# Query and key rows by a scratch in DRAM, logarithm rows issued by ScalarE, and a floor in two pieces

### Which function is being tuned?

```python
mod = (silu(c) @ wmod)                       # six shifts, scales and gates a batch
ga, gb = (2 * (g >= 0) - 1) * max(abs(g), 0.25)
h = layernorm(x) * (1 + ca) + sa
q, k, v = split(h @ in_proj.T + bias)
scores = q @ k.T * SCALE + (key - query) * slope[head]
attn = max(softmax(where(causal, scores, -inf)), 1e-10)
x = x + ga * ((attn @ v) @ out_w.T + out_b)
h = layernorm(x) * (1 + cb) + sb
# the two best of 8 experts: low-rank additions to a shared gated network (704 wide)
x = x + gb * ffn(h)
```

### What does the change do?

Query and key parts are first written to a scratch tensor in DRAM and read back from it as rows: for the keys of an octet six transfers become one write and three reads, for the queries one write is added ahead of six reads. ScalarE issues the writes and reads of the first step's keys, SyncE the others. The parts' buffer comes free once the write has ended. The three logarithm rows of an octet go in one transfer, issued by ScalarE and no longer in three by SyncE. V is cleared by VectorE, not GpSimd; ScalarE issues the first load of wmod. Several weight loads move behind the first two steps' rows. The first scores stand ahead of the gates' broadcasts in the order. In the second halves the floor of 2,048 columns is taken in two pieces of 1,024. The timetable's aims are shifted.

```diff
-    FLOORS = ([(0, 1536, 2)], [(0, 1536, 2), (1536, 3584, 6)])
+    FLOORS = ([(0, 1536, 2)], [(0, 1536, 2), (1536, 2560, 4), (2560, 3584, 6)])
...
-        FIRST, PACE_A, FIRST_F, PACE_F, AHEAD = 24.3, (15.0, 25.2), 76.0, 9.72, 23.6
+        FIRST, PACE_A, FIRST_F, PACE_F, AHEAD = 26.8, (14.8, 25.2), 75.8, 9.57, 23.1
...
-            step("pe", "gwide", b, cost=0.86, aim=FIRST - 4 + b, after=[("grows",)], take=True)
+            step("pe", "gwide", b, cost=0.86, aim=FIRST + 10 + b, after=[("grows",), ("p1", 0, 8)], take=True)
...
+        scratch = nc.dram_tensor("qk_scratch", (NQK, 2, 3, P, HS), BF16, kind="Internal").ap()
...
         def rows_of_keys(queue, s, n, landed):
-            for row, part in enumerate(PARTS_K):
-                queue.dma_start(KA[row * DH:(row + 1) * DH, keys_of(s // 2, s % 2), n * HK:(n + 1) * HK, :],
-                                qk_p[:, KT + n, part, :]).then_inc(sem[f"{landed}_{n}"], 16)
+            for row, many in K_RUNS:
+                queue.dma_start(KA[row * DH:(row + many) * DH, keys_of(s // 2, s % 2), n * HK:(n + 1) * HK, :],
+                                scratch[KT + n, s % 2, 0:many].rearrange("c (d h) q -> (c d) h q", d=DH)).then_inc(sem[f"{landed}_{n}"], 16)
...
+                elif kind == "write":
+                    s, n = key
+                    need("qk_split", 2 * s + n + 1)
+                    need(f"rows_landed_{n}", rows_landed(s - 2))
+                    for t in PAIRS[n][:1 if s == 0 else 2]:
+                        sp.dma_start(scratch[t, s % 2].rearrange("c p q -> p c q"), qk_p[:, t]).then_inc(sem[f"parts_out_{n}"], 16)
                 elif kind == "regroup":
...
+                    sp.wait_ge(sem[f"parts_out_{n}"], 16 + 32 * s)
...
-                    for row, part in enumerate(PARTS_Q):
-                        sp.dma_start(QA[row * DH:(row + 1) * DH, s % 2, n * HK:(n + 1) * HK, :],
-                                     qk_p[:, n, part, :]).then_inc(sem[f"rows_landed_{n}"], 16)
+                    for row, many, part in Q_RUNS:
+                        for i in range(many):
+                            sp.dma_start(QA[(row + i) * DH:(row + i + 1) * DH, s % 2, heads, :],
+                                         scratch[n, s % 2, part].rearrange("(d h) q -> d h q", d=DH)).then_inc(sem[f"rows_landed_{n}"], 16)
...
-            nc.gpsimd.memset(V[:], 0.0).then_inc(sem["zero_done"], 1)
...
+            act.dma_start(wmod_s[:, :, 0:2 * D], wmod.rearrange("(k p) n -> p k n", p=P)[:, :, 0:2 * D]).then_inc(sem["wmod_in"], 16)
...
+                elif kind == "write_k":
+                    n, = key
+                    need("qk_split", n + 1)
+                    act.dma_start(scratch[KT + n, 0].rearrange("c p q -> p c q"), qk_p[:, KT + n]).then_inc(sem[f"keys_out_{n}"], 16)
                 elif kind == "regroup_k":
                     n, = key
-                    need("qk_split", n + 1)
+                    act.wait_ge(sem[f"keys_out_{n}"], 16)
                     rows_of_keys(act, 0, n, "first_keys_landed")
...
-                elif kind == "lrow":      # SyncE
-                    s, k = key
-                    need("lse_evac", octet(s, k))
-                    for i in range(3):
-                        sp.dma_start(QA[R_NORM + i:R_NORM + i + 1, s % 2, k * HK:(k + 1) * HK, :].rearrange("o h (i q) -> o (h i) q", q=P),
-                                     lse_t[i * LC:(i + 1) * LC, :]).then_inc(sem["lse_landed"], 16)
+                elif kind == "lrow":      # ScalarE
+                    s, k = key
+                    need("lse_evac", octet(s, k))
+                    act.dma_start(QA[R_NORM:R_NORM + 3, s % 2, k * HK:(k + 1) * HK, :], lse_t[:]).then_inc(sem["lse_landed"], 16)
...
+            nc.vector.memset(V[:], 0.0).then_inc(sem["v_zero"], 1)
```

More of the change, by code:

```diff
@@ L119, in adaln_block @@
     K_RUNS = ((0, 3), (3, 2), (5, 1))
-    PARTS_Q = [part for _, many, part in Q_RUNS for _ in range(many)]
-    PARTS_K = [part for _, many in K_RUNS for part in range(many)]
+    Q_DMAS = sum(many for _, many, _ in Q_RUNS)
     def p1_units(u, g):
@@ L165, in rows_landed @@
     def rows_landed(s):
-        return 16 * (len(PARTS_Q) * (s + 1) + len(PARTS_K) * s)
+        return 16 * (Q_DMAS * (s + 1) + len(K_RUNS) * s)
     def octet(s, k):
@@ L176, in timetable @@
     def timetable():
-        FIRST, PACE_A, FIRST_F, PACE_F, AHEAD = 24.3, (15.0, 25.2), 76.0, 9.72, 23.6
-        SHIFT = dict(down_t=19, share=10, p2=-4, h1T=7, down_o=14, lse=-6, hi=-4, xhat2=-1, max=-1, pickT=5, h2=1, lora0=1, u=12, lcopy=-2, log=19, v=4, v_sb=-4, x1=-1, pick=-1, gw1=2, split=16, um1=2, lora1=4, qk=-2, exp2=-9, g1=-2, t1=-4, att=-6, t0=-2, weigh=4, s1=-14, lrow=-16, mask=-4, floor=1, logit=-1, regroup=-2, write=8, gw0=4, top=3, exp1=1, xhat1=4)
+        FIRST, PACE_A, FIRST_F, PACE_F, AHEAD = 26.8, (14.8, 25.2), 75.8, 9.57, 23.1
+        SHIFT = dict(down_t=23, share=9, p2=-12, h1T=7, down_o=22, lse=-11, hi=-4, xhat2=7, max=1, pickT=3, h2=-7, lora0=1, u=12, lcopy=-2, log=19, v=4, v_sb=-4, x1=-5, pick=-1, gw1=2, split=14, um1=2, lora1=12, exp2=-17, g1=-2, att=-7, t0=-2, weigh=2, s1=-14, lrow=-15, mask=-12, floor=2, logit=-1, regroup=6, write=8, gw0=4, top=3, xhat1=3, s0=4, pv=1, lset=-8, floor_d=-4, h1=-7, b2=16, result=-4, zinv=-8)
         t = Timetable(8, SHIFT)
         step = t.step
-        t.arrivals = {("in", n): at for n, at in dict(x=4.5, x2=8.5, wqkv=12.5, wmod=7.2, wmod_rest=17.0, rows=14.0).items()}
+        t.arrivals = {("in", n): at for n, at in dict(x=3.7, x2=8.5, wqkv=12.9, wmod=7.2, wmod_rest=17.0, rows=14.0).items()}
         start = [FIRST]
@@ L186, in timetable @@
             start.append(start[-1] + PACE_A[o // 2 % 2])
-        step("pe", "mod", 0, cost=4.5, aim=0, after=[("in", "wmod")], take=True)
+        step("pe", "mod", 0, cost=3.6, aim=0, after=[("in", "wmod")], take=True)
         step("dve", "modt", 0, cost=0.4, aim=1, after=[("mod", 0)], gives=("mod", 0))
-        step("pe", "mod", 1, cost=3.6, aim=FIRST - 6, after=[("in", "wmod_rest")], take=True)
+        step("pe", "mod", 1, cost=2.0, aim=FIRST - 6, after=[("in", "wmod_rest"), ("h1T", 1)], take=True)
         step("dve", "modt", 1, cost=0.4, aim=FIRST - 5, after=[("mod", 1)], gives=("mod", 1))
@@ L194, in timetable @@
         step("dve", "slopes", cost=3.2, aim=12, after=[("modt", 0)])
-        step("pool", "slope_rows", cost=8.0, aim=14, after=[("slopes",)], lag=3.0)
-        step("sp", "load", 1, cost=1.5, aim=12, lag=6.0)
-        step("pool", "load", 2, cost=4.5, aim=FIRST + 1, after=[("regroup", 0, 1)], lag=4.0)
+        step("pool", "slope_rows", cost=7.2, aim=14, after=[("slopes",)], lag=3.0)
+        step("pool", "load", 2, cost=4.2, aim=FIRST + 1, after=[("lse", 0, 1)], lag=4.0)
         step("sp", "load", 3, cost=4.0, aim=FIRST + 12, after=[("regroup", 1, 1)], lag=10.0)
@@ L201, in timetable @@
         for b in range(B):
-            step("pe", "gwide", b, cost=0.86, aim=FIRST - 4 + b, after=[("grows",)], take=True)
-            step("act", "gates", b, cost=0.5, aim=FIRST - 4 + b, after=[("gwide", b)], gives=("gwide", b))
+            step("pe", "gwide", b, cost=0.86, aim=FIRST + 10 + b, after=[("grows",), ("p1", 0, 8)], take=True)
+            step("act", "gates", b, cost=0.5, aim=FIRST + 10 + b, after=[("gwide", b)], gives=("gwide", b))
         for n, (first, many) in enumerate(LN1_BLOCKS):
@@ L207, in timetable @@
             step("act", "seed1", n, cost=0.15, aim=aim, after=[("stat", n)])
-            step("dve", "rstd1", n, cost=1.7, aim=aim, after=[("seed1", n)])
+            step("dve", "rstd1", n, cost=1.7, aim=aim, after=[("seed1", n), n == 1 and ("modt", 0)])
         for s in range(NST):
@@ L221, in timetable @@
                 step("pe", "qk", s, n, cost=1.75, aim=ahead + n, after=[("h1", s), ("in", "wqkv")], take=True)
-                step("act", "hi", s, n, cost=0.75, aim=ahead + n, after=[("qk", s, n), s and ("regroup", s - 1, n), s == 1 and ("regroup_k", n)])
+                step("act", "hi", s, n, cost=0.75, aim=ahead + n, after=[("qk", s, n), s and ("write", s - 1, n), s == 1 and ("write_k", n)])
                 step("dve", "split", s, n, cost=1.8, aim=ahead + n, after=[("hi", s, n)], gives=("qk", s, n))
                 if s == 0:
-                    step("act", "regroup_k", n, cost=3.0, aim=ahead + n, after=[("split", s, n)], lag=3.0)
-                step("sp", "regroup", s, n, cost=3.0 if s == 0 else 6.0, aim=ahead + n, after=[("split", s, n), s > 1 and ("p2", s - 2, N2[u] * (n + 1) // 2 - 1)], lag=3.0)
+                    step("act", "write_k", n, cost=0.8, aim=ahead + n, after=[("split", s, n)], lag=2.5)
+                step("sp", "write", s, n, cost=0.8 if s == 0 else 1.6, aim=ahead + n, after=[("split", s, n), s == 1 and ("regroup", 0, 1), s > 1 and ("regroup", s - 2, n)], lag=2.5)
+                if s == 0:
+                    step("act", "regroup_k", n, cost=2.0, aim=ahead + n, after=[("write_k", n), n and ("regroup_k", 0)], lag=3.0)
```

(70 more changed lines are left out.)

### Where does the old version spend its time?

One profiled execution on the slowest core, in us unless ns is written; L12 is line 12 of the kernel. 1 busy time (PEld: TensorE's weight loads), 2 busy tenths in 40 slices (PEclk: granted clock), 3 DMA queues, 4 the chain that ended last, 5 costly groups with the idle time before them and its releaser, 6 DMA issues.

```text
span 556.4 us, 10465 instructions
## 1 busy us (share of the span) xinstructions
PE 505.6 (91%) x3376; PEld 381.1 (68%) x3376; DVE 409.6 (74%) x1317; ACT 309.7 (56%) x936; POOL 283.5 (51%) x548
## 2 busy tenths in 40 slices
PE   3885678989989998999999899998999999999996
PEld 2652236757767686777777677775786788788884
DVE  6649577986688798878978995898978554745443
ACT  2139796438557677783786578576686612212110
POOL 8528351644456555465754446665545534434442
PEclk9987576979989999999999899999999999999999
DMA  8786530220021002113000130220000000000000
GB/s 245 150 100 111 192 109 2 59 57 1 25 66 27 21 3 75 39 26 92 21 3 0 47 90 3 58 60 1 20 3 2 2 0 20 1 20 0 2 19 20
DMA packets 39095, 24.91 MB, mean 45 GB/s; under 512 B 6272, under 2 KB 37760, under 8 KB 39040
## 3 DMA queue, kind: packets, MB, share of 16 engines
q1 hardware_dynamic: 35872, 21.30, 15.0%
q0 software_dynamic: 1440, 2.16, 1.5%
q10 hardware_dynamic: 1728, 0.79, 1.3%
HBM read 9.22 MB, written 2.10 MB: 20 GB/s over the span
## 4 chain that ended last, share of the span: by engine, by line
PE 51%; DVE 23%; ACT 7%; SPq 6%; issue 5%; POOL 3%; DMA 3%; ACTq 1%; POOLq 0%; DVEq 0%
PE ps L1179 9%; PE ps L1192 9%; PE ps L1102 6%; PE ps L1212 5%; DVE ps L875 5%; PE ps L1081 4%; PE ps L1204 3%; PE ps L1036 3%; PE ps L1205 3%; ACT prob L710 3%; ACT ps L688 2%; SPq L456 2%; PE ps L1124 2%; SPq L503 2%; PE ps L1063 2%
## 5 line engine op out<-in xcount | busy, mean ns | idle before, releaser
L688 ACT ACTIVATE ps<-ps,shift 128x256 f32<-128x256 f32 (+3 forms) x256 | 128.9, 512 | 44.8 <-DVE shift L875 44.0
L875 DVE CUSTOM_DVE_ANT_0 ps<-ps,masks 128x256 f32<-128x256 f32 (+3 forms) x256 | 119.3, 514 | 14.5 <-PE ps L1065 12.2
L710 ACT ACTIVATE prob<-ps 128x512 f32<-128x512 f32 x160 | 83.9, 626 | 13.3 <-PE ps L1081 13.3
L1192 PE MATMUL ps<-um,b 128*128 128x256 f32 x320 | 85.2, 390 | 3.3 <-DVE act L960 3.1
L1179 PE MATMUL ps<-h2T,w 128*128 128x256 f32 x352 | 85.1, 383 | 0.2 <-ACT ps L688 0.2
L633 POOL TENSOR_TENSOR gsum<-act,pickWT 128x256 f32<-128x256 f32 (+1 forms) x48 | 38.0, 792 | 90.8 <-DVE act L960 90.3
L948 DVE SCALAR_TENSOR_TENSOR sil<-sil,ps 128x256 f32<-128x256 f32 (+1 forms) x96 | 39.8, 416 | 55.2 <-ACT sil L765 30.8
L1179 PEld LDWEIGHTS ps<-h2T,w 128*128 128x128 f32 x352 | 64.4, 190 | 10.8 <-issue 1.4
L885 DVE TENSOR_SCALAR prob<-prob 128x1536 f32<-128x1536 f32 (+1 forms) x48 | 52.6, 1107 | 24.9 <-POOL prob L607 16.8
L607 POOL TENSOR_SCALAR_AFFINE_SELECT prob<-prob 128x512 f32<-128x512 f32 x64 | 45.5, 729 | 49.6 <-ACT prob L710 49.5
L1192 PEld LDWEIGHTS ps<-um,b 128*128 128x128 f32 x320 | 57.9, 192 | 13.1 <-DVE um L941 2.4
(11 more groups left out here) (150 smaller groups left out, 888.6 us busy)
## 6 DMA issues: line engine op xcount, KB each, us to landing
QA<-qk_p SPq DMA_DIRECT2D x96, 64.0 KB, 2.6
KA<-qk_p SPq DMA_DIRECT2D x84, 64.0 KB, 2.6
result<-xs SPq DMA_DIRECT2D x8, 256.0 KB, 2.1
xs<-in_x SPq DMA_DIRECT2D x1, 1536.0 KB, 8.3
w<-in_w13T SPq DMA_DIRECT2D x1, 1408.0 KB, 7.4
prob<-in_wmod POOLq DMA_DIRECT2D x1, 1024.0 KB, 10.1
KA<-qk_p ACTq DMA_DIRECT2D x12, 64.0 KB, 6.0
QA<-lse_t SPq DMA_DIRECT2D x48, 4.0 KB, 1.7
```

Source lines behind the costliest of these rows:

```text
L688: last = activation(scores, scores, ACT.Exp, scale=-1.0, bias=shift[:, s % 2, h, blk % 2:blk % 2 + 1], accum_out=zsum[:, s % 2, h, blk % 2 ...
L710: activation(prob_of(s, g)[:, at * 512:(at + 1) * 512], bank_of("p2", s, i), ACT.Exp).then_inc(sem["p2_exp"], 1)
L875: last = nc.vector.tensor_tensor_reduce(out=scores, in0=scores, in1=qmask[:, S - wide:S], scale=-1.0, scalar=3.3e38, op0=ALU.add, op1=ALU. ...
L1192: last = mm(dst[:, j * HS:(j + 1) * HS], b13[:, c0 + j * P:c0 + (j + 1) * P], um[:, s % 2, 2 * slot + j, :], start=False, stop=True, skip_ ...
```

### How long did it take before?

| what | value |
|---|---|
| time, median of 3 runs | 556.32 us (554.88 to 556.72) |
| the profiled execution | 558.21 us, span 556.4 us |
| busy: TensorE, VectorE, ScalarE, GpSimd | 505.6, 409.6, 309.7, 283.5 us |
| first matmul of the first pass of scores (p1) | at 39.32 us |
| first matmul of the second pass (p2) | at 65.09 us |
| TensorE's waits for the floor, ahead of pv (line 1102) | 4.2 us in 6 waits |
| issue to landing, median: a part's rows, a logarithm row | 2.6 us, 1.7 us |

### What was expected?

The prediction took TensorE to bound the kernel from 120 us on, with start losses carried to the end. Its terms, 7.3 + 2 - 2 + 1, gave about 8 us gained: 548 us, range 541 to 554.

### Did it help?

Slower: a run takes 1.8% more time than it did.

The changed kernel takes 565.66 us (median of 4 runs, 563.5 to 568.83) against 555.6 us for the kernel before on the same chip: ratio 1.0175, 95% interval 1.0137 to 1.0214. The profiled execution took 566.08 us, its span is 564.3 us.

The account below looks back on a forecast made before the run.

Parts of the forecast that it names:

- from 120 us on, where TensorE bounds the kernel: From 120 us on: TensorE, busy 39.34 of 40 us from 320 to 360, leaves little to gain on other engines.
- the way to slower that it named: Scratch-write waits hold the second half's rows, row issues delay exponentials in full stretches: 560 us; chance of slower 0.08.
- The first scores sooner by 1 to 3 us: At the start: fewer key-row issues on ScalarE, scores no longer behind the gates' matmuls; counted as 2 us in the sum.
- The row 7.3 us sooner: At the start: first logarithm row, issued by ScalarE behind its copy, lands after about 2.4 us instead of 9.65.
- The 2 us taken off because ScalarE is full: From 50 to 60 us: exponentials pulled forward displace others on the full ScalarE, so 2 us is subtracted.
- The floor in two pieces, 1 us gained: Second halves: the split shortens the last piece before the value matmuls; 1 us gained of TensorE's 4.2 us of waits.

### Why was the prediction wrong?

The forecast was 548 us, with 541 to 554 as the range and a chance of 0.08 for slower; the kernel took 565.66 us against 555.6.

**The main cause of the outcome is the order of the instructions, not the work that was changed.** The change also moved the aims, costs and conditions from which the timetable plans, which reshuffles every engine's queue. With all of the changed work but the old order the kernel took 556.36 us; with all of the old work but the new order, 565.64 us. The prediction priced transfers, waits and floor pieces one by one and treated the shifted aims as if they changed nothing. That is the step that failed outright: it had no term for the new order in the sum. It also held that from 120 us on, where TensorE bounds the kernel, a change on other engines can do little; there the time was lost, with TensorE busy 36.01 us of the 40 from 320 to 360 us instead of 39.34. And the way to slower that it named (waits for the scratch writes, row issues delaying exponentials) is not what happened, since that work in the old order cost nothing.

**Why the order costs time is settled in part.** The same 1,317 VectorE instructions took 423.8 us with the old work in the new order and 409.6 in the kernel before. The surplus lies in instructions that ran over 300 ns longer than the shortest of their kind, 59 of them instead of 30, and every one of these ran beside GpSimd's work: in the changed kernel a cast that takes 0.43 us alone took 1.31 us during an addition of GpSimd and ended 0.28 us after it. TensorE's waits for VectorE and GpSimd from 80 us on grew from 11 to 19 us. With GpSimd's gated-network operations cut to one column in both orders, these waits were 11 and 13 us, and the gap between the orders fell from 9.5 to 3.6 us. The Trainium skill's page "SBUF — State Buffer" (Who interferes with whom) says that VectorE and GpSimd share one pair of ports by an exclusive lock, and that whoever comes second is blocked for the other's whole instruction. The cast that ended 0.28 us after GpSimd's addition agrees. What share of the 9.5 us is VectorE held up by GpSimd, what is GpSimd's own queue, and which moves in the order bring it about was not separated.

**The first scores sooner by 1 to 3 us:** right in direction, too small in size. They began at 33.45 us instead of 39.32, 5.9 us sooner, but it led to almost nothing: the first logarithm row was copied at 56.80 us, 1.7 us later than before. Between the two stood the gates' broadcasts, now behind the first scores on TensorE (from 42.5 to 49.7 us, at clock 0.50, which is 1.2 GHz), and VectorE's split beside GpSimd's additions.

**The row 7.3 us sooner:** the logarithm row, which the second pass of scores needs, was to land 2.4 us after its copy instead of 9.65. That was wrong twice. The landing was priced at the median of 1.7 us, though the last of this row's three transfers had taken 4.54 us in the kernel before; now it was under way together with the weights, and issue to landing took 7.12 us while the DMA engines were 0.97 busy. The Trainium skill's page "Trainium Kernel Development and Optimization" (Key Constraints) says that the queues of all engines run on the same 16 DMA engines, and that issuing from several of them saves only issue time. The 7.12 us of a row that ScalarE issued among SyncE's weights agree. And a row that lands sooner was worth little: in the old order with the weights held back a row landed in 2.03 us, and the second pass still began at 63.74 us, 1.1 us sooner than without that, because TensorE's queue held the first pass's scores ahead of it, paced by ScalarE. The trace before already bounded the gain: TensorE's wait for that row was 3.4 us, not 7.3, and in the changed kernel it is 3.6 us still. The 9.65 us from copy to second pass was read as a wait, though during most of it TensorE, VectorE and ScalarE had other work that stood first.

**The 2 us taken off because ScalarE is full,** so that exponentials pulled forward displace others, was the right thought and too small. The start as a whole gained 0.2 us (the first output projection at 86.40 us instead of 86.60), where 8 us had been summed, 7 of them there.

**The floor in two pieces, 1 us gained:** no gain can be measured. TensorE's waits for the floor were 4.6 us in the changed kernel and 4.2 before. In the kernel before, with its order kept, two pieces gave 555.96 us against 556.17; in the changed kernel, one piece gave 563.1 against 565.66, with intervals that overlap.

### What carries over to other kernels?

When a change also moves the numbers from which a program plans its order, the order is a change of its own: run the new work in the old order and the old work in the new before any single transfer is blamed or praised. A length between two events on a chain bounds what can be gained only as far as the consumer sits idle in it; read the idle time before the consumer's own row. And when the same instructions are busy longer in one trace than in the other, look at what the neighbouring engine does at those moments.

### What was not expected of the hardware?

A VectorE instruction on two columns can take as long as one of GpSimd's large ones: in the changed kernel the 13 instructions of one line of the inverse root (2 or 4 columns) take a median of 171 ns and at most 1,199 ns, where the kernel before has 168 to 170 ns (other lines of the same computation reach 685 ns there).

```profile
L796 DVE TENSOR_SCALAR re<-ra x13: 168/171/1199, 7.6 to 478.8; 128x2 f32<-128x2 f32 x10, 128x4 f32<-128x4 f32 x3
```

The two long ones both ran beside a GpSimd addition on 512 columns, of 1.27 to 1.29 us, and ended 24 ns after it.

The trip of the rows through DRAM cost the kernel nothing that could be measured, though it is longer: a query row's read from the scratch landed in 2.3 us at the median (2.6 before, from SBUF), but behind a write of 2.4 us. The whole change's work in the old order took 556.36 us.
